# Cross attention: the value products of a group's last three head pairs move into the next group's log products, with new orders on ScalarE, VectorE and TensorE

**Profiler page.** The page is one execution under the profiler, slowest core; times in us unless marked ns, Lnnn a source line. Parts: engine busy times, 40 slices in busy tenths (PEclk is TensorE's granted clock), DMA queues, the critical chain, the costliest instruction groups (busy, mean ns, idle before and its releaser), DMA issues.

```text
span 1182.2 us, 22468 instructions
## 1 busy us (share of the span) xinstructions
PE 1105.9 (94%) x7000; PEld 962.8 (81%) x7000; DVE 865.2 (73%) x2561; ACT 700.1 (59%) x1302; POOL 755.2 (64%) x811
## 2 busy tenths in 40 slices
PE   4899999999999999999999698998899999999996
PEld 3799989998998999899998587787677777877774
DVE  3778778777877877887878566675577777677764
ACT  3566666656666666666665545545566566656653
POOL 5778778777877877787876243441266556555664
PEclk8999999999999999999999899999999999999998
DMA  8400000010000000000000111111123333333431
GB/s 247 97 1 1 1 28 2 1 29 2 2 1 28 2 1 28 2 2 1 1 2 1 34 48 27 32 48 28 47 101 117 119 110 117 110 118 107 121 108 61
DMA packets 43771, 57.06 MB, mean 48 GB/s; under 512 B 6856, under 2 KB 20112, under 8 KB 43664
## 3 DMA queue, kind: packets, MB, share of 16 engines
q1 hardware_dynamic: 43664, 55.74, 15.8%
HBM read 46.80 MB, written 2.62 MB: 42 GB/s over the span
## 4 chain that ended last, share of the span: by engine, by line
PE 66%; DVE 15%; issue 6%; POOL 4%; ACT 3%; DMA 2%; SPq 1%; DVEq 0%; POOLq 0%; ACTq 0%
PE bank L1685 14%; PE bank L1542 9%; PE bank L1544 9%; PE bank L1543 8%; PE bank L1537 5%; PE bank L1675 4%; PE bank L1759 4%; PE bank L1661 3%; DVE bank L1499 3%; POOL gated L859 3%; DVE hmax L1373 2%; PE bank L1653 2%; DVE eh_lo L1510 2%; PE bank L1706 2%; PE bank L1749 1%
## 5 line engine op out<-in xcount | busy, mean ns | idle before, releaser
L859 POOL TENSOR_TENSOR gated<-silu,spread 128x512 f32<-128x512 f32 x128 | 165.0, 1291 | 130.7 <-ACT silu L1115 106.6
L716 POOL TENSOR_TENSOR y_lo<-y,y_hi 128x512 fp32r<-128x512 f32 x96 | 122.6, 1277 | 117.3 <-ACT y_hi L911 117.3
L1685 PE MATMUL bank<-w,hid 128*128 128x128 f32 x1536 | 186.8, 275 | 2.0 <-DVE hid L1173 1.4
L1685 PEld LDWEIGHTS bank<-w,hid 128*128 128x128 f32 x1536 | 178.9, 192 | 3.4 <-DVE hid L1173 2.2
L918 ACT ACTIVATE leaky<-bank 128x512 f32<-128x512 f32 x192 | 114.7, 598 | 88.8 <-PE bank L1544 81.6
L1510 DVE TENSOR_TENSOR eh_lo<-bank,eh_hi 128x512 fp32r<-128x512 f32 x136 | 93.4, 687 | 67.2 <-ACT eh_hi L1105 66.7
L1173 DVE TENSOR_TENSOR hid<-bank,leaky 128x512 f32<-128x512 f32 x192 | 129.6, 679 | 2.3 <-ACT leaky L918 1.9
L909 ACT ACTIVATE y<-bank,ln_cols 128x512 f32<-128x512 f32 x96 | 75.2, 784 | 83.1 <-PE bank L1537 81.7
L1115 ACT ACTIVATE silu<-bank 128x512 f32<-128x512 f32 x136 | 81.3, 598 | 68.7 <-PE bank L1544 66.8
L1542 PE MATMUL bank<-y_hi,w_hi 128*128 128x512 f32 x240 | 104.6, 436 | 10.8 <-POOL y_lo L716 4.4
L1105 ACT ACTIVATE eh_hi<-bank 128x512 fp32r<-128x512 f32 x136 | 81.3, 598 | 49.9 <-DVE bank L1499 46.3
(11 more groups left out here) (254 smaller groups left out, 3143.3 us busy)
## 6 DMA issues: line engine op xcount, KB each, us to landing
spread<-comb_rows SPq DMA_DIRECT2D x256, 128.0 KB, 2.9
q_stack<-qp_hi SPq DMA_DIRECT2D x64, 64.0 KB, 2.0
q_stack<-qp_lo SPq DMA_DIRECT2D x32, 64.0 KB, 2.0
out_x<-final SPq DMA_DIRECT2D x8, 256.0 KB, 2.8
w_in<-in_L_attn_w SPq DMA_DIRECT2D x6, 256.0 KB, 2.5
w<-in_L_attn_w SPq DMA_DIRECT2D x6, 256.0 KB, 3.4
ctx_rows<-in_ctx SPq DMA_DIRECT2D x1, 512.0 KB, 11.6
comb_rows<-comb_t SPq DMA_DIRECT2D x8, 64.0 KB, 1.6
```

Source lines behind the costliest of these rows:

```text
L716: pool.tensor_tensor(lo[:], y[:], hi[:].bitcast(F32), ALU.subtract).then_inc(s_lo, 1)
L859: pool.tensor_tensor(gated[:, at, :], silu[:, at, :], spread[:, p % SPREADS, :], ALU.mult).then_inc(mx["gated"], 1)
L1685: ins = pe.matmul(res_ps[:, t, :], hid[:, c, t * P:(t + 1) * P], w_2[par(n3)][:, c, :], start=(c == 0), stop=(c == FC - 1))
```

**Starting point.**

- median of 3 runs: 1180.66 us (1180.48 to 1182.59)
- the profiled execution's own time: 1183.94 us
- its span in the trace: 1182.2 us
- granted TensorE clock, mean: 0.985
- TensorE busy (PE): 1105.9 us, 94%
- VectorE (DVE), ScalarE (ACT), GpSimd (POOL) busy: 73%, 59%, 64%
- chain that ended last: PE, DVE, issue: 66%, 15%, 6%
- TensorE busy from 740 to 770 us (inside cross attention): 27.96 of 30.00 us

**Computes.**

```python
def _L0_xattn_ref(q, kv, Wq, Wkv, Wc):          # q (16, 256, 128), kv (16, 64, 128), 16 heads of 8
    qp = jnp.einsum('bld,ed->ble', q, Wq)
    scores = jnp.einsum('bld,bmd->blm', qp, kv)
    idx = jnp.argmax(scores, axis=-1)
    mem = jnp.take_along_axis(kv, idx[..., None], axis=1)
    mk, mv = jnp.split(jnp.einsum('bld,ed->ble', mem, Wkv), 2, axis=-1)
    qh = qp.reshape(b, l, h, dh).transpose(0, 2, 1, 3)
    logits = jnp.einsum('bhld,bmd->bhlm', qh, mk) * scale
    attn = jax.nn.softmax(logits, axis=-1)
    out = jnp.einsum('bhlm,bmd->bhld', attn, mv).transpose(0, 2, 1, 3).reshape(b, l, d)
    return jnp.einsum('bld,ed->ble', out, Wc)

x = _layernorm(x + _L0_attn_ref(x, ...), axis=-1)
x = _layernorm(x + _L0_xattn_ref(x, ctx_1024, ...), axis=-1)
x = _layernorm(x + _L0_ffn_ref(x, ...), axis=-1)
```

**Modification.** The value products of pairs 5, 6 and 7 leave the turn in which their exponentials are made, and run in the next turn behind the log products of tiles 0, 1 and 2. `prob_t` grows from six buffers to eight. The transposes of the sums run behind the last log product, the scores ahead of the logits' second part, the projection behind the value products of pair 2 instead of ahead of those of pair 0. On ScalarE the widening of the inverses comes behind the queries' copy, and the key copies ahead of the copies of the lower sums. On VectorE the inverse comes behind all four maxima, the statistics of the next group behind the maxima's low part, and the keys and values ahead of the residual and of the routing. The sums have bank 7 for all groups.

```diff
--- before.py
+++ after.py
@@ -60,9 +60,11 @@
 
 HLOW = 32
 PV_LAG = 5
-PROBS = 6
+PROBS = 8
+TAIL = 3
 
 MEMORY_AT = 0
+PROJECT_AT = 2
 
 QUERIES_AT = 2
 
@@ -91,7 +93,7 @@
 DOWN_LAG = 2
 
 
-ROUTE_AT, WEIGHTS_AT = 4, 5
+ROUTE_AT = 4
 LAST_AT = 1
 OUT_AT = 3
 NORM_AT = 5
@@ -523,9 +525,9 @@
 
             return bank[:, 7 if is_group(n, last_group) else 1, :].rearrange("p (t n) -> p t n", t=GT)
 
-        def den_ps(n):
-
-            return bank[:, 5 if is_group(n, last_group) else 1, :]
+        def den_ps():
+
+            return bank[:, 7, :]
 
         def misc_ps(n):
 
@@ -1042,8 +1044,6 @@
                     cross_rows_out(i)
                 if is_group(i, first_group + 1):
                     stack_zeros(1)
-                if (i - 2).real and not is_group(i - 2, last_group):
-                    cross_widen(i - 2)
                 if routes_first(i):
                     expert_rows(first_group)
                     expert_in_act(first_group, 0)
@@ -1053,6 +1053,9 @@
                     act.activation(hmax_t[:], bank[:, 1, :], ACT.Copy).then_inc(cx["hmaxhi"], 1)
                 if i.real:
                     cross_queries_out(i)
+                if (i - 2).real and not is_group(i - 2, last_group):
+                    cross_widen(i - 2)
+                if i.real:
                     cross_queries_high(i)
                 if n.real:
                     for p in range(XPAIRS):
@@ -1065,10 +1068,10 @@
                         act.activation(prob_t[p % PROBS][:], bank[:, 2 + p % 4, :], ACT.Exp).then_inc(cx["exp"], 1)
                         if routes_first(i) and p == ROUTE_AT:
                             expert_in_act(first_group, 1)
+                if i.real:
+                    cross_blocks(i)
                 if n.real:
                     cross_weights_out(n, 0)
-                if i.real:
-                    cross_blocks(i)
                 if routes_first(i):
                     expert_in_act(first_group, 2)
 
@@ -1376,7 +1379,7 @@
             def inverse(n):
 
                 dve.wait_ge(cx["dent"], n.done())
-                turned = den_ps(n).rearrange("p (t h d) -> p t h d", t=GT, d=XD)
+                turned = den_ps().rearrange("p (t h d) -> p t h d", t=GT, d=XD)
                 dve.reciprocal(den_rec[:], turned[:, :, :, 0]).then_inc(cx["rden"], 1)
 
             def cross_residual(n):
@@ -1394,37 +1397,33 @@
                 if n1.real:
                     for t in range(GT):
                         head_max(n1, t)
-                        if t == 1 and n2.real:
-                            inverse(n2)
 
                     dve.wait_ge(cx["hmax"], n1.done(GT))
                     dve.tensor_copy(hmax[:, :, HLOW:HLOW + XH], hmax[:, :, 0:XH]).then_inc(cx["hmax2"], 1)
-                if (i + 1).real:
-                    cross_stats(i + 1)
+                if n2.real:
+                    inverse(n2)
                 if n1.real:
                     dve.wait_ge(cx["hmaxhi"], n1.done())
                     low = hmax_t[HLOW:2 * HLOW, :]
                     dve.tensor_tensor(low, bank[HLOW:2 * HLOW, 1, :], low.bitcast(F32), ALU.subtract).then_inc(cx["hmaxs"], 1)
                 if routes_first(i):
                     rows_low(first_group)
+                if (i + 1).real:
+                    cross_stats(i + 1)
+                if i.real:
+                    cross_find(i)
+                    cross_one_hot(i)
                 if n2.real:
-                    if is_group(n2, last_group):
-                        inverse(n2)
                     dve.wait_ge(cx["rect"], n2.done())
-                    ins = dve.tensor_tensor(xo_t[:], den_ps(n2), xo_raw[:], ALU.mult)
-                    ins.then_inc(cx["xo"], 1)
-                if i.real:
-                    cross_find(i)
-                if i.real:
-                    cross_one_hot(i)
+                    dve.tensor_tensor(xo_t[:], den_ps(), xo_raw[:], ALU.mult).then_inc(cx["xo"], 1)
+                if i.real:
+                    cross_chosen(i)
+                    cross_keys_values(i)
                 if n2.real and not is_group(n2, last_group):
                     cross_residual(n2)
                 if routes_first(i):
                     for step in range(ROUTE_STEPS):
                         route(first_group, step)
-                if i.real:
-                    cross_chosen(i)
-                    cross_keys_values(i)
 
             def route(n, step):
 
@@ -1763,13 +1762,10 @@
             def turn_sums(n):
 
                 summed = fixed(pe, n.done(2))
-                read = fixed(pe, (n - 1).done()) if (n - 1).real and not is_group(n, last_group) else None
                 pe.wait_ge(ident_ok, 1)
                 pe.wait_ge(cx["den"], summed)
-                if read is not None:
-                    pe.wait_ge(cx["res"], read)
                 for t in range(GT):
-                    ins = pe.transpose(den_ps(n)[:, t * P:(t + 1) * P], xo_t[:, t * P:(t + 1) * P], ident[:])
+                    ins = pe.transpose(den_ps()[:, t * P:(t + 1) * P], xo_t[:, t * P:(t + 1) * P], ident[:])
                 ins.then_inc(cx["dent"], 1)
 
             def turn_inverses(n):
@@ -1778,7 +1774,7 @@
                 pe.wait_ge(ident_ok, 1)
                 pe.wait_ge(cx["dwide"], widened)
                 for t in range(GT):
-                    ins = pe.transpose(den_ps(n)[:, t * P:(t + 1) * P], den_wide[:, t, :], ident[:])
+                    ins = pe.transpose(den_ps()[:, t * P:(t + 1) * P], den_wide[:, t, :], ident[:])
                 ins.then_inc(cx["rect"], 1)
 
             def cross_project(n):
@@ -1796,12 +1792,19 @@
                     if n1.off < 2 and n1.reg is None:
                         pe.wait_ge(cx["zero"], 5 + n1.off)
                     log_max(n1, 0)
+                if n2.real:
+                    weighted(n2, XPAIRS - TAIL)
+                if n1.real:
                     if is_group(n1, first_group):
 
                         pe.wait_ge(s_x3, ITEMS)
                     log_max(n1, 1)
-                if n1.real and n2.real:
-                    turn_sums(n2)
+                if n2.real:
+                    weighted(n2, XPAIRS - TAIL + 1)
+                if n1.real:
+                    log_max(n1, 2)
+                if n2.real:
+                    weighted(n2, XPAIRS - TAIL + 2)
                 if i.real:
                     if n1.real:
 
@@ -1812,8 +1815,9 @@
                     pe.wait_ge(cx["key"], n1.done(KEY_STEPS, 4))
                     expert_in(first_group, 0)
                 if n1.real:
-                    log_max(n1, 2)
                     log_max(n1, 3)
+                    if n2.real:
+                        turn_sums(n2)
                     logits_t(n1, 0, 0)
                     logits_t(n1, 1, 0)
                     maxed = fixed(pe, n1.done())
@@ -1827,28 +1831,23 @@
                 if n1.real:
                     logits_t(n1, 2, 0)
                     logits_t(n1, 3, 0)
+                if i.real:
+                    cross_scores(i)
+                if n1.real:
                     for p in range(4):
                         logits_t(n1, p, 1)
-                        if p == 0 and n2.real:
+                        if p == 1 and n2.real:
                             turn_inverses(n2)
-                if i.real:
-                    cross_scores(i)
                 if routes_first(i):
                     expert_in(first_group, 1)
                 if n1.real:
                     for p in range(4, PV_LAG + 1):
                         logits_t(n1, p, 0)
                         logits_t(n1, p, 1)
-                if n2.real and not is_group(n2, last_group):
-
-                    if n1.real:
-                        pe.wait_ge(cx["hmaxs"], n1.done())
-                    cross_project(n2)
-                if n1.real:
                     pe.wait_ge(cx["vals"], n1.done())
                     if n2.real:
                         pe.wait_ge(cx["den"], n2.done(2))
-                for p in range(XPAIRS):
+                for p in range(XPAIRS - TAIL):
                     if n1.real:
                         weighted(n1, p)
                         if p + PV_LAG + 1 < XPAIRS:
@@ -1856,8 +1855,13 @@
                             logits_t(n1, p + PV_LAG + 1, 1)
                     if i.real and p == MEMORY_AT:
                         cross_memory(i)
-                    if routes_first(i) and p == WEIGHTS_AT:
-                        expert_in(first_group, 2)
+                    if n2.real and not is_group(n2, last_group) and p == PROJECT_AT:
+
+                        if n1.real:
+                            pe.wait_ge(cx["hmaxs"], n1.done())
+                        cross_project(n2)
+                if routes_first(i):
+                    expert_in(first_group, 2)
 
             def expert_in(n, stage):
                 hi, lo = xb_hi[n.slot(2)], xb_lo[n.slot(2)]
```

(15 more changed lines are left out.)

**Effect.** Run time went down by 0.67%.

The changed kernel takes 1177.71 us (median of 9 runs, 1176.23 to 1181.38); the kernel before, over a longer series that includes the three runs shown above, 1183.79 us (median of 9, 1180.48 to 1191.25). The medians differ by 6.1 us. The ratio is 0.9933 with a 95% interval of 0.9914 to 0.9952, that is 0.67% or 7.9 us faster (5.7 to 10.2 us), and the difference of the medians lies inside it. The profiled execution of the changed kernel was the slowest of the nine, so its span is 2.5 us shorter and not 8.

What follows compares the result with a forecast made beforehand. The prediction took TensorE as nearly the bound in cross attention. Its sum was 1180.7 us, less 4 in the turns, plus 1.5 at the end, giving 1178 us; range 1172 to 1182.5 us.

Steps and rivals of the forecast that it cites:

- +1.5 us at the end: Routing of the first group: its projection now comes behind three value products and two pairs of logits, costing 1.5 us.
- The next turn's first log product waits near 1 us for the keys: Between chosen rows and next log product: TensorE arrives after about 4.6 us, keys come after 5.6, wait near 1 us.
- 0.6 us a turn in seven turns, -4 us: Cross attention turns: the part from chosen rows to next log product shrinks from 6.3 to 5.6 us, saving 4 us overall.
- 1.5 us in seven turns, 10 us at most: Cross attention: TensorE's waits for the maxima, 0.8 and 0.7 us a turn, cap the saving at 10 us.
- The offset that was forecast: At the end: the first group's expert rows start earlier, no longer waiting for the inverses, offsetting part; no size given.
- Most of the 1.5 us is filled: Log products of a turn: 2.6 us of moved value products fill most of TensorE's 1.5 us of waits for maxima.
- The stated way to the slow side: Moved products delay scores 1 us a turn: turns 0.4 us longer, routing 1.5 us later, 1185 us; slower had chance 0.17.

**Why the size was missed and the direction was right.**

The forecast was -4 us in the turns and +1.5 us at the end, 2.5 us less than 1180.7 us, stated as 1178 us. The measured gain is 0.67%, 7.9 us, with an interval of 5.7 to 10.2 us (the medians differ by 6.1 us). The time of 1177.71 us meets the forecast number only because the kernel before took 1183.79 us in the longer series and not the 1180.66 us that the forecast started from. That is luck: a gain of 0.67% on 1180.66 us would be 1172.8 us. The direction was right, the gain was two to three times the forecast, because the gain in the turns was sized at less than a third and the loss at the end at about half or less.

**The cause of the gain.** A steady turn of cross attention went from 21.71 to 19.96 us, because value products fill TensorE's waits for the maxima and the keys are ready sooner. TensorE had waited 0.8 us in the log products and 0.7 us ahead of the maxima's transposes; three pairs of value products, 0.86 us each, now run there. With the products put back and all new orders kept, both waits returned and the turn was 21.50 us. That kernel still took 0.9953 of before (0.9930 to 0.9975), which is not told apart from the changed kernel's 0.9933: what the move gains in the turns, 10.7 us in the traces, the changed kernel mostly loses again where the first group is routed. With the products moved and the main orders left as before (the kernel took 1.0023 of before), the maxima were not waited for but the keys were, 1.8 us a turn, and the turn was 22.25 us. Neither half makes the short turn; together they do. The move's worth shows in the time only with the routing turn mended: the changed kernel with the projection ahead of the value products in that one turn took 0.9879 of before (0.9846 to 0.9912).

**"The next turn's first log product waits near 1 us for the keys": wrong, and the main miss.** The arrival was right: 4.6 us forecast, 4.57 us measured. The keys were mis-sized: their 5.6 us after the chosen rows' last matmul were taken over unchanged, although the change reorders VectorE and ScalarE on that very path. In them lay about 1.4 us of waiting on GpSimd, whose norm of the residual ran beside VectorE's key operations (0.97 us instead of 0.16, 0.88 instead of 0.29). ScalarE's copies of the sums, ahead of the key copies, ended at the same time (753.57 us, the key parts at 753.41), so both had to go. The change puts the keys ahead of the residual, so that norm starts later, and the key copies ahead of the sums' copies; the keys take 4.06 us. With the value products moved, the key copies first on ScalarE and only GpSimd held back, the wait for the keys fell from 1.8 to 0.25 us and the turn from 22.25 to 20.73 us; with VectorE's keys ahead of the residual instead it was 20.72 us. What ScalarE's order is worth alone is not shown.

**"0.6 us a turn in seven turns, -4 us": mis-sized by this.** The forecast split the turn at the chosen rows' last matmul. The part from the log product to there stayed as long, as forecast (21.71 - 6.27 = 15.44 us before, 19.96 - 4.57 = 15.39 us after). The part from there to the next log product was to go from 6.3 to 5.6 us, set by the keys; it went to 4.57 us, set by TensorE's own work. At full clock that is 1.75 us a turn. From the second turn to the routing turn the traces differ by 14.1 us, not 4.

**"1.5 us in seven turns, 10 us at most": too low a ceiling.** Seven times 1.75 us is 12.3 us at full clock. TensorE's idle time fell by 1.2 us a turn; its busy time, taken as fixed because no matmul was removed, fell by nearly 0.6 us too (19.68 to 19.11 us with 121 matmuls in either turn). With the moved products but the scores and the projection in their old places it was 19.59 us, so this part goes with those places; why is open.

**The clock: a missing term.** Two of five turns before had a stretch at 1.2 GHz behind the waits for the maxima, 1.26 us each; no steady turn after has one. It was not in the sum.

**"+1.5 us at the end": right in kind, too small.** The projection behind three value products does delay the routing: from the first maximum of that turn to the last step of the combine weights it is 22.7 us before and, at whole clock, 25.6 us, 2.9 us more. With the projection early in that turn alone it was 22.5 us, so the delay was gone. The offset that was forecast is there but small: TensorE's wait for the expert rows went from 2.7 to 2.0 us. A second part was not in the forecast: the last group's three value products stand between the combine weights and the first expert product. With them in their own turn the first gated product came 6.96 us after the last step of the weights instead of 8.65 us. It took the place and the half clock together: three traces with these products in the changed place and the clock down have 8.5 to 8.65 us, two with the full clock 6.90 and 7.24 us, three without them 6.96 to 7.03 us, two of these with the clock down. Its share in the median stays open. In the profiled execution TensorE ran much of this turn at 1.2 GHz, which cost 4.9 us more; that execution was the slowest of nine, and its span shows 2.5 us of gain where the medians show more.

**"Most of the 1.5 us is filled": right.** The two waits went from 10.0 us in fourteen times to 2.3 us in three. Idle time of 0.5 us ahead of the sums' transposes (0.4 us before) and 0.3 us for the queries' copy remained.

The stated way to the slow side, the scores 1 us later and the keys' loop setting the pace, did not come about: the stretch up to the chosen rows stayed at 15.4 us, and the keys were ready 0.5 us ahead of their use.

**What to carry to other kernels.**

When work is moved out of the stretch that hides a chain, as value products were here from behind the chosen rows, the chain must be made shorter in the same change, or the wait only moves (1.5 us for the maxima became 1.8 us for the keys). Before a span of operations is taken as a chain's length, compare each with its shortest occurrence: a four-column operation that takes 0.97 us in one turn and 0.16 us in another was, here, a wait for another engine. Before a saving is read from one pair of traces, it has to be held against the whole kernel's times: here the orders alone and the orders with the move were 1.5 us a turn apart and not told apart in time, as one turn at the edge gave the difference back. An order that is good for the steady turn has to be priced again for the turn at the edge, where the same place sits on another chain.

**What the runs showed of the hardware.**

- A VectorE operation with two inputs in SBUF was held until a GpSimd operation beside it ended, and the profile counts this as busy time: 0.97 us for four columns, ending within 0.02 us of GpSimd's operation. With GpSimd held back it took 0.16 us in every turn.
- TensorE's granted clock fell to 1.2 GHz after waits of no more than 0.8 us each (TensorE busy 0.43 and 0.31 us in the two microseconds ahead of the fall). It happened in two of five turns of the same form. The kernel before spread from 1180.00 to 1189.85 us in one series, at mean granted clocks of 0.994 and 0.981.
- After TensorE's wait of 5.7 us for the combine weights the twelve value products took 3.99 us at half clock, against 0.86 us for four at full clock. After a wait of 2.2 us at the same place the clock was down in two traces (0.57 from 832 to 836 us in one) and whole in two others (1.00 from 834 to 842 us in one).
